# The group norm's pass over a sixteenth as one ScalarE activation

**Profile.** How to read it: one execution, slowest core, us unless ns; L and a number is a source line. 1 busy time by engine, 2 the same in 40 slices (tenths; PEclk the granted TensorE clock), 3 DMA queues, 4 the chain that set the end, 5 groups by cost and what they waited for, 6 DMA issues and landing times.

```text
span 2489.4 us, 113697 instructions
## 1 busy us (share of the span) xinstructions
PE 1435.3 (58%) x51920; PEld 1292.2 (52%) x51920; DVE 1712.5 (69%) x3999; ACT 412.6 (17%) x582; POOL 893.3 (36%) x1656
## 2 busy tenths in 40 slices
PE   2165185558465745664485457567552537378994
PEld 2155175447454735563375347556541436378983
DVE  2767987778778776967777778678826325576663
ACT  0021123111212221131113111312210201000000
POOL 0324554335444544534454435445524340000000
PEclk9576678667787867796779768877775778679997
DMA  4212113141122122221313131122002020000000
GB/s 119 68 36 54 52 44 65 45 95 39 37 75 67 38 70 63 45 52 57 71 38 71 45 91 26 37 43 48 3 12 61 3 61 8 9 1 0 0 0 2
DMA packets 282444, 109.16 MB, mean 44 GB/s; under 512 B 277888, under 2 KB 277888, under 8 KB 277888
## 3 DMA queue, kind: packets, MB, share of 16 engines
q1 hardware_dynamic: 279424, 101.62, 16.9%
q10 hardware_dynamic: 2560, 0.53, 0.1%
HBM read 68.16 MB, written 33.95 MB: 41 GB/s over the span
## 4 chain that ended last, share of the span: by engine, by line
PE 45%; DVE 26%; issue 16%; POOL 6%; ACT 2%; ACTq 1%; DMA 1%; SPq 1%; DVEq 0%; POOLq 0%
PE pair L641 30%; PE pair L936 6%; DVE hold L1334 5%; DVE tt L1332 5%; POOL ll L566 3%; POOL tp L564 2%; DVE dn L1328 2%; PE pair L693 2%; DVE stats L1254 1%; DVE hold L1315 1%; DVE rec L1326 1%; PE sums L756 1%; DVE tt L1359 1%; PE pair L869 1%; POOL xq L574 1%
## 5 line engine op out<-in xcount | busy, mean ns | idle before, releaser
L564 POOL TENSOR_TENSOR tp<-dn,ll 128x31 f32<-128x31 f32 (+15 forms) x744 | 363.3, 488 | 834.7 <-DVE dn L1328 806.8
L566 POOL TENSOR_TENSOR ll<-ll,tp 128x31 f32<-128x31 f32 (+15 forms) x744 | 400.3, 538 | 58.3
L1334 DVE TENSOR_TENSOR hold<-hold,tt 128x961 f32<-128x961 f32 (+30 forms) x744 | 384.1, 516 | 25.7
L1332 DVE TENSOR_TENSOR tt<-hold,dn 128x961 f32<-128x961 f32 (+30 forms) x744 | 378.3, 508 | 25.5
L641 PE MATMUL pair<-vv,factor_t 32*32 32x96 f32 (+1 forms) x4096 | 148.4, 304 | 129.1 <-DVE factor_t L1357 95.7
L641 PE MATMUL pair<-rows 32*32 32x64 f32 x8192 | 164.5, 245 | 85.3 <-issue 73.8
L641 PE MATMUL pair<-vv,gg 32*32 32x64 f32 x8192 | 169.4, 246 | 67.5 <-issue 67.4
L641 PEld LDWEIGHTS pair<-vv,gg 32*32 32x32 f32 x8192 | 154.3, 127 | 97.7 <-issue 97.6
L641 PE MATMUL pair<-vv 32*32 32x64 f32 (+1 forms) x8192 | 168.9, 231 | 59.3 <-issue 52.9
L641 PEld LDWEIGHTS pair<-vv,factor_t 32*32 32x32 f32 x4096 | 132.5, 143 | 134.8 <-DVE factor_t L1357 96.0
L641 PEld LDWEIGHTS pair<-rows 32*32 32x32 f32 x8192 | 152.4, 126 | 94.4 <-issue 82.8
(11 more groups left out here) (301 smaller groups left out, 2382.7 us busy)
## 6 DMA issues: line engine op xcount, KB each, us to landing
rows<-normed SPq DMA_DIRECT2D x256, 128.0 KB, 3.3
gx<-x_dram SPq DMA_DIRECT2D x16, 1024.0 KB, 5.3
normed<-gx SPq DMA_DIRECT2D x16, 1024.0 KB, 4.5
xq<-x_dram SPq DMA_DIRECT2D x128, 128.0 KB, 3.0
out_dram<-xq SPq DMA_DIRECT2D x128, 128.0 KB, 2.4
straight<-normed ACTq DMA_DIRECT2D x16, 16.0 KB, 1.9
old<-out_dram SPq DMA_DIRECT2D x16, 16.0 KB, 1.9
xs<-x_dram ACTq DMA_DIRECT2D x16, 16.0 KB, 2.0
```

The lines of the kernel that those rows point to most:

```text
L564: link(nc.gpsimd.tensor_tensor(area, dn[:, k, k + 1:H].unsqueeze(2).broadcast_to([P, n, m]), ll[:, k, 0:m].unsqueeze(1).broadcast_to([P, n ...
L566: link(nc.gpsimd.tensor_tensor(ll[:, k + 1:H, 0:m], ll[:, k + 1:H, 0:m], area, ALU.subtract))
L1332: link(nc.vector.tensor_tensor(area, row.unsqueeze(2).broadcast_to([P, n, n]), down.unsqueeze(1).broadcast_to([P, n, n]), ALU.mult))
L1334: link(nc.vector.tensor_tensor(rest, rest, area, ALU.subtract))
```

**Timings so far.**

| what | value |
|---|---|
| median of 3 runs | 2483.72 us (2480.61 to 2484.03) |
| the profiled execution's own time | 2491.14 us |
| its span in the profile | 2489.4 us |
| mean granted TensorE clock | 0.763 of full speed |
| DVE (VectorE) busy | 1712.5 us, 69% of the span |
| PE (TensorE matmul) busy | 1435.3 us, 58% |
| POOL (GpSimd) busy | 893.3 us, 36% |
| ACT (ScalarE) busy | 412.6 us, 17% |
| chain that ended last | PE 45%, DVE 26%, issue 16%, POOL 6%, ACT 2% |

**Reference program.**

```python
def _gn(v, G=8, eps=1e-05):                    # v is (64, 16, 64, 64): two maps to a group
    g = v.reshape(B_, G, C_ // G, H_, W_)
    m = jnp.mean(g, axis=(2, 3, 4), keepdims=True)
    s = jnp.var(g, axis=(2, 3, 4), keepdims=True)
    return ((g - m) / jnp.sqrt(s + eps)).reshape(v.shape)

def _L0_conv_ref(W):
    W_eps = W + EPS * I                        # EPS = 1e-4
    alpha = 2.0 / (_fro(W_eps) + 1e-08)
    X = alpha * jnp.swapaxes(W_eps, -2, -1)
    for _ in range(5):
        X = X @ (2.0 * I - W_eps @ X)
    ...                                        # pinv(W_eps) where X is not finite or the residual is over 1

x = x + _L0_conv_ref(_gn(x))
```

**Patch.** ScalarE makes the pass over `gx` as one activation, gx = scale * gx + bias, with the scale and the bias in a column each. VectorE computes the bias, -mean times the reciprocal, and signals; the addition on the diagonal becomes a function of its own, `shift`, which waits for ScalarE. In VectorE's queue `shift` stands two pivots after the point where the pass stood, for both sixteenths; ahead of the loop it follows directly. In ScalarE's queue the activation follows the square root.

```diff
@@ block.scalar
+            def normal(w):
+
+                act.wait_ge(s_scale, w + 1)
+                nc.scalar.activation(gx, gx, ACT.Identity, scale=gm_[:, 3:4], bias=gm_[:, 2:3]).then_inc(s_normal, 1)
...
             for w in range(2):
                 deviation(w)
+                normal(w)
...
                 if h < EIGHTHS:
                     deviation(2 * h)
+                    normal(2 * h)
                 if 0 <= f < EIGHTHS:
                     second_product(f, 0)
...
                 if h < EIGHTHS:
                     deviation(2 * h + 1)
+                    normal(2 * h + 1)
                 if t < EIGHTHS:
                     first_product(t, 0)
...
@@ block.vector
             def normalise(w):
                 ve.wait_ge(s_dev, w + 1)
                 link(nc.vector.reciprocal(gm_[:, 3:4], gm_[:, 3:4]))
-                link(nc.vector.tensor_scalar(gx, gx, gm_[:, 0:1], gm_[:, 3:4], ALU.subtract, ALU.mult))
+                nc.vector.scalar_tensor_tensor(gm_[:, 2:3], gm_[:, 0:1], -1.0, gm_[:, 3:4], ALU.mult, ALU.mult)\
+                  .then_inc(s_scale, 1)
+
+            def shift(w):
+
+                ve.wait_ge(s_normal, w + 1)
                 for b in range(2):
                     on = gx[:, H * b:H * b + 2016:M + 1]
                     last = nc.vector.tensor_scalar(on, on, diag[:, b:b + 1], None, ALU.add)
                 last.then_inc(s_norm, 1)
...
                 normalise(w)
+                shift(w)
...
                 for c in range(4):
                     if then:
                         turn_v(f, c)
                     if now:
                         pivots(1, t, 3 + 2 * c, 5 + 2 * c)
+                    if h < EIGHTHS and c == 0:
+                        shift(2 * h)
...
                 if h < EIGHTHS:
                     normalise(2 * h + 1)
                 if then:
-                    pivots(3, f, 2, H)
+                    pivots(3, f, 2, 4)
+                if h < EIGHTHS:
+                    shift(2 * h + 1)
+                if then:
+                    pivots(3, f, 4, H)
                     factor(3, f)
```

More of the change, by code:

```diff
@@ L284, in build @@
         s_norm = sem("s_norm")
+        s_scale = sem("s_gn_scale")
+        s_normal = sem("s_gn_normal")
         s_arows = [sem(f"s_arows{i}") for i in range(2)]
```

**Estimate beforehand.** VectorE and TensorE hand work to each other, so what delays `turn_v` delays the step. The terms summed to 10 to 13 us at most, taken as 6: 2490 us, 8 times in 10 between 2482 and 2498.

**Outcome.** Change in run time: +0.8%.

| | before | after |
|---|---|---|
| median (range), six runs each | 2482.16 us (2476.32 to 2486.57) | 2499.01 us (2494.93 to 2510.01) |
| ratio of after to before | 1 | 1.008, 95% interval 1.0064 to 1.0095 |
| the profiled execution's own time, its span | 2491.14 us, 2489.4 us | 2510.01 us, 2508.1 us |
| mean granted TensorE clock of the profiled execution | 0.763 | 0.759 |

What follows compares the result with a forecast made beforehand.

Steps and rivals of the forecast that it cites:

- the wait that was forecast: First sixteenth: `turn_v` starts 0.7 us later, or 1.4; 1.1 to 1.8 us in each of six steps, 7 to 10 us.
- the halving of the sum: Whole kernel: of 10 to 13 us at most, TensorE's other waits swallow part, so 6 us was taken.
- the price of the second sixteenth: Second sixteenth: `first_product` held from 548.51 to about 550.2; some 0.5 us of delay in each of seven steps, 3 us.
- ScalarE's pass takes 1.86 us: ScalarE's pass over 2048 elements: 1.86 us, estimated from 0.81 us for 768 elements and 1.02 for 1024.
- The one-column operation takes about 0.2 us: VectorE gains a one-column operation of about 0.2 us and loses a pass of 1.35 us, or 2.05 when slowed.
- VectorE's gain there vanishes in its wait for the root: Second sixteenth: VectorE's gain of 1.15 us vanishes in its idle 7.16 us for the root.
- Ahead of the loop about 1 us more, in the first step about 1 us less: Two serial passes ahead of the loop cost about 1 us more; the first step, without `turn_v`, saves VectorE about 1 us.
- The rival by which there would be no loss: TensorE's pace hides late `turn_v` and `first_product`; VectorE keeps about 0.3 us a step: 2482 us; chance of within 0.2% 0.34.

**Why the prediction had the right sign and too small a size.**

The main cause of the loss is the wait that was forecast: ScalarE's pass over `gx` stands ahead of `second_product` in ScalarE's queue, `turn_v` on VectorE waits for `second_product`, and TensorE waits for `turn_v`. From the reciprocal to the last `turn_v` it took 17.81 us before (18.24 in one step) and 19.55 us after in five steps, and 17.10 and 18.72 us in the first step that has a `turn_v`; over the six steps that adds up to 9.9 us, of the 16.85 us by which the kernel became slower. With the first sixteenth's pass alone on ScalarE the kernel took 10.2 us more. With the pass moved behind that work the distance fell to 17.26 us, and the six halves of steps around it, 511.8 us with the change (mean of two profiles), to 502.3 us, near the 498.2 us of before. Two smaller causes were measured by themselves: an idle ScalarE pass ahead of the second sixteenth's `first_product` cost 3.5 us, and a diagonal and store two pivots later cost 4.2 us. The three add up to 17.6 us.

TensorE's clock is not the main cause. TensorE was busy 17.4 us longer in the first pair of profiles, but 6.8 us longer in a second pair (1428.1 and 1434.9 us, granted clock 0.765 and 0.762), while the spans were 18.7 and 16.7 us longer. And the 9.9 us lie in a stretch of VectorE's rows in which no wait of VectorE ends on TensorE.

The prediction was 2490 us, 8 times in 10 up to 2498; the time is 2499.01 us. Two steps failed: the halving of the sum, and the price of the second sixteenth, in which the later store was put at nothing. Point by point:

- *`turn_v` starts 0.7 us later, or 1.4 where the old pass took 1.35 us; 1.1 to 1.8 us a step, 7 to 10 us in all.* The mechanism held, and the 9.9 us are the top of the range; the term was mis-sized at its low end. The first `turn_v` came 1.44 us later in the five steps in which the old pass was slowed (2.60 us behind the reciprocal before, 4.04 after), and 1.31 us in the other. Two figures behind it were too small.
- *ScalarE's pass takes 1.86 us.* It took 2.09 to 2.10 us, in all 16. The slope from rows with 768 and 1024 columns was applied to an operation with another fixed part: scale and bias are columns here. The Trainium skill, ScalarE: Activation LUTs, What ACT_TABLE_LOAD costs, gives 186 ns + 0.833 ns a column and about 93 ns for each pointer operand; an estimate from that page is 2.08 us for 2048 columns and two such operands, and the trace agrees with 2.09.
- *The one-column operation takes about 0.2 us.* It took 0.16 us where GpSimd was idle and 0.98 to 0.99 us in five of the six steps: in one of them it ended at 459.00, just as GpSimd's addition into `xq` (456.63, 2.35 us) ended at 458.98. In the same five steps the old pass had taken 2.05 us instead of 1.35; the change did not take this collision away but moved it onto the path to ScalarE. The Trainium skill, SBUF — State Buffer, Who interferes with whom, says that a VectorE instruction with two SBUF inputs contends with a GpSimd instruction that reads SBUF, by an exclusive lock, and that issue order decides which of them blocks; the trace agrees, 0.99 against 0.16 us.
- *The second sixteenth costs some 0.5 us in each of seven steps, 3 us, and VectorE's gain there vanishes in its wait for the root.* The gain did vanish (10.83 us of idle time against 7.16). But this step failed in its size: the cost was 8.3 us with that pass alone on ScalarE. An idle activation at its place, with nothing else changed, cost 3.5 us, which is the forecast term; and TensorE's wait for these readings, none there before, is 3.0 and 3.6 us over six steps in the two profiles of the change. The rest was not in the sum.
- *What the sum left out:* the change also stores each sixteenth two pivots later, and the row loads follow the store. With this alone done to the kernel before, it lost 4.2 us, and 15.4 us when the store was put later still; the addition on the diagonal, 0.41 us on VectorE, moved with the store each time. How much of the 4.2 us belongs to either sixteenth was not measured.
- *The sum is 10 to 13 us at most; TensorE's other waits will swallow part, so 6.* This is the other step that failed: nothing was swallowed. In all six steps VectorE ran from the reciprocal to the last `turn_v` without idling before, but for 0.46 us in one step, and stood still for 2.86 us there with the change, so the wait counts whole, less what VectorE saved in its own work. The stretch ahead of the reciprocal is unchanged, 10.66 us a step, and the one behind the last `turn_v` did not make up for the delay: the first half of the steps shows 13.7 us more (mean of two profiles each), over the 9.9 us by which `turn_v` came late. TensorE did have slack: in these halves its waits for `turn_v` grew from 11.9 and 10.6 us to 29.3 and 30.0, while its idle time put down to issue fell from 130.0 and 130.1 us to 110.7 and 116.3. It was not TensorE that set the time there. On the 2483.72 us of before, the sum of 13 us taken whole gives 2496.7 us, and with the 4.2 us of the later store 2500.9.
- *Ahead of the loop about 1 us more, in the first step about 1 us less.* The second reciprocal came 0.98 us later; by the start of the second step the change was 1.11 us ahead, so that about 2 us were saved between. But this start lies at 237.19 and 238.61 us in the two profiles of before, so these terms are within the scatter.

The rival by which there would be no loss, that TensorE's own pace hides the late `turn_v`, fell as well: the delay of `turn_v` was there in full at the end of each step's first half.

Open is by what the late store slows TensorE. Its idle time in that case is put down to issue, not to a semaphore. The DMA records of the traces say what ends such idle times: of the 2108 of 0.8 us or more in the ten profiles, 2101 ended 1.1 to 1.75 us behind the end of a packet of the instruction queue q8, which moves 396 packets of 16 KB a run. So TensorE waits there for its instructions. In the step shown, with the very late store, such a packet began 5.77 us behind the one before it, and 3.34 us at the same place in the kernel before. But over all profiles these stops in `h_square` took 1.58 us in the mean with a burst of transfers beside them (11 of them) and 1.61 us without (301), so that the burst delays the instructions is a reading that is not shown.

**What to carry to other kernels.**

Before moving work to an engine that is 17% busy, look at what stands behind the new work in that engine's queue and who waits for it: the price is paid there, not in the share. Put the work where the queue idles, but then follow its result as well, as a store that leaves later can meet the busy engine in a worse stretch. And where the engine that is made to wait ran through without idling before, count its wait in full, whatever slack the engine behind it has.

**What the runs showed of the hardware.**

TensorE stops for 1 to 2 us about every 128 matmuls in the runs of small matmuls of `h_square`, also in the kernel before: the timeline of its second profile has

```profile
1041.48 1.60 PE L642 MATMUL pair<-gg 32*32 32x32 f32 x128 [1.40 <-issue]
1045.09 1.80 PE L642 MATMUL pair<-gg 32*32 32x32 f32 x128 [2.00 <-issue]
```

Each matmul comes with a weight load, so 128 of them are 256 instructions. The Trainium skill, Runtime: NRT & Kernel Launch, Instruction fetch mechanics, has the sequencer's store refilled by its own queue in blocks of 256 instructions, mostly hidden; the spacing agrees, but here 1.40 to 2.00 us were not hidden, and 2.94 us once beside a burst of transfers, and the measurement decides. The two stops shown ended 1.36 and 1.43 us behind an instruction packet's end.

The new function brought no table load: the page after has 16 instructions more on ScalarE than before (598 against 582), all of them are the pass, and each of the two traces has one table load.
